# LSTM masks by broadcast transfers, the pick triggered by the output row, the output stage by tile, compress and embedding reordered

### Which function is being tuned?

```python
out = jnp.einsum('bg,egp->bep', x, weight * mask[None]) + bias      # embedding, 5000 genes
...
logits = flat_x @ router_w + router_b                               # LSTM experts, E = 8, K = 2
top_vals, top_idx = jax.lax.top_k(logits, K)
rw = jax.nn.softmax(top_vals, axis=1)
mask = (top_idx.T[:, None, :] == jnp.arange(E)[None, :, None])
expert_x = mask[..., None] * flat_x[None, None]                     # each track is a sequence
gates = xt @ Wi + h @ Wh + b                                        # scanned over the rows
c = sigmoid(f_) * c + sigmoid(i_) * tanh(g_);  h = sigmoid(o_) * tanh(c);  y = h @ Wo + bo
y = jnp.einsum('ken,nk,keno->no', mask, rw, out)
...
w = silu(k @ aw1_w + aw1_b) @ aw2_w + aw2_b                         # last layer, compress
...
zn = _l2norm(z, G * H * DV) * wz_g1                                 # last layer, output stage
h1 = silu(zn @ wz_w1 + wz_b1)
h1n = _l2norm(h1, 2 * FF) * wz_g2
out = silu(h1n @ wz_w2 + wz_b2)
```

### Which lines change?

Embedding: the tail is taken in the middle of the gene tiles, and what follows the sum runs in two halves, the first of the copies on ScalarE. LSTM: the masks are written to memory as rows and read back spread to 128 partitions, 16 steps by transfer, of which the first step waits for the first transfer alone; ScalarE copies the turned masks; the coefficients spread in two halves; POOL makes the pick of step t + 1 once the output row of group 0 of step t is there. Compress: the products for the query bias move behind the first latent products, their copies to ScalarE, the sum to the end. Output stage: work by tile, the scale of the second norm applied after the second product, its factor g2 in the copy of the transposed tiles, and its sum of squares from bn_stats.

```diff
# token_embedding
+        order = list(range(GENE_TILES))
+        order.insert(GENE_TILES // 2, GENE_TILES)
-            for n in range(GENE_TILES + 1):
+            for n in order:
...
-            nc.vector.tensor_tensor(summed[:, :, :].rearrange("p e f -> p (e f)"), acc[:, :], bias[:, :],
-                                    ALU.add).then_inc(s_sum, 1)
-            dve.wait_ge(s_swap, 1)
-            nc.vector.tensor_copy(feat[:, :, :].rearrange("p b e -> p e b"), swap[:, :, :]).then_inc(s_swapped, 1)
+            for q in range(2):
+                cols = slice(q * HALF, (q + 1) * HALF)
+                nc.vector.tensor_tensor(flat[:, cols], acc[:, cols], bias[:, cols], ALU.add).then_inc(s_sum, 1)
+            dve.wait_ge(s_swap, 2)
+            swapped_half(nc.vector.tensor_copy, 1).then_inc(s_swapped, 1)
...
# lstm_experts
+            for q in range(2):
+                half = slice(q * HALF, (q + 1) * HALF)
+                sp.wait_ge(s["mT"], q + 1)
+                sp.dma_start(mask_rows[:, half], maskT[:, half]).then_inc(s["kept"], 16)
+            sp.wait_ge(s["kept"], 32)
+            for lo in range(0, TOKENS, NEAR):          # NEAR = 16 steps * PLACES
+                sp.dma_start(maskB[:, :, lo:lo + NEAR],
+                             mask_rows[:, lo:lo + NEAR].unsqueeze(0).broadcast_to([P, TRACKS, NEAR])
+                             ).then_inc(s["rest"] if lo else s["near"], 16)
...
             def body(t, parity, first, last):
-                if first >= 2:
-
-                    pool.wait_ge(s["pickps"], t - 1)
-                nc.gpsimd.tensor_tensor(
-                    pick[:, parity, :, :], ...
+                if last:
+                    return
+
+                pool.wait_ge(h_row[0], t + 1)
+                if first >= 1:
+                    pool.wait_ge(s["pickps"], t)
+                picks(t + 1, 1 - parity)
...
-            for r in range(TRACKS):
-                act.wait_ge(s["bps"], 2 * r + 1)
-                a(maskB[:, r, 0:HALF], psG[:, 2 * r % 4, :], ACT.Copy).then_inc(s["bact"], 1)
+            for q in range(2):
+                act.wait_ge(s["mps"], q + 1)
+                a(maskT[:, q * HALF:(q + 1) * HALF], psP[0:TRACKS, q, :], ACT.Copy).then_inc(s["mT"], 1)
+            act.wait_ge(s["bothps"], 1)
+            a(bothT[:, :], psG[0:MOE, 2:4, :].rearrange("p a n -> p (a n)"), ACT.Copy).then_inc(s["bothT"], 1)
...
-            for r in range(TRACKS):
-                dve.wait_ge(s["bps"], 2 * r + 2)
-                v.tensor_copy(maskB[:, r, HALF:TOKENS], psG[:, (2 * r + 1) % 4, :]).then_inc(s["bdve"], 1)
...
-            for u in range(2 * TRACKS):
-                r, q = u // 2, u % 2
-                if u >= 4:
-                    pe.wait_ge(s["bact"] if q == 0 else s["bdve"], r - 1)
-                mm(psG[:, u % 4, :], ident16[:, r:r + 1].broadcast_to([TRACKS, P]),
-                   maskT[:, q * HALF:(q + 1) * HALF], start=True, stop=True).then_inc(s["bps"], 1)
...
# compress, TensorE: from before the transposes of the tokens to behind the products with aw2
             for g in range(GROUPS8):
                 heads_of = slice(P + g * GHEADS, P + (g + 1) * GHEADS)
                 bq = w("bq")[:, g * GHEADS:(g + 1) * GHEADS]
                 mm(psM[:, 0, heads_of], w("wk")[:, g * P:(g + 1) * P], bq, start=True, stop=True)
                 ins = mm(psM[:, 1, heads_of], w("bk")[:, g:g + 1].broadcast_to([P, P]), bq, start=True, stop=True)
+            ins.then_inc(s["kbqps"], 1)
...
# project_out, VectorE
             for i in range(TILES):
-                ins = v.tensor_scalar(hacc[:, i, :], hacc[:, i, :], rz[:, i:i + 1], float(ZDIM) ** 0.5,
-                                      ALU.mult, ALU.mult)
+                if i + 2 < TILES:
+                    normed(i + 2)                      # one scalar_tensor_tensor: hacc * rz + w1_b
+                statistics(i)                          # bn_stats of h1
...
-            o.after(v.tensor_tensor(sq[:, :, :], h1[:, :, :], h1[:, :, :], ALU.mult))
-            o.after(v.tensor_reduce(ss[:, :], sq[:, :, :], AX, ALU.add))
...
             for i in range(TILES):
-                ins = v.tensor_scalar(h1[:, i, :], h1[:, i, :], rh[:, i:i + 1], float(FF2) ** 0.5,
-                                      ALU.mult, ALU.mult)
-            o.after(ins)
-            v.tensor_tensor(h1[:, :, :], h1[:, :, :], w("g2").unsqueeze(1).broadcast_to([P, TILES, FF2]), ALU.mult
-                            ).then_inc(s["h1n"], 1)
+                dve.wait_ge(s["ops"], i // PER + 1)
+                v.scalar_tensor_tensor(out[:, i, :], psO[:, i * P:(i + 1) * P], rh[:, i:i + 1], w("w2_b"),
+                                       ALU.mult, ALU.add).then_inc(s["sum"], 1)
```

More of the change, by code:

```diff
@@ L244, in _, with swapped_half @@
                                      .broadcast_to([ROWS, EMB // 2])).then_inc(s_bias, 16)
+        def swapped_half(copy, q):
+            places = feat[:, :, :].rearrange("p b (h q e) -> p q h e b", h=2, q=2)[:, q]
+            return copy(places, swap[:, q, :, 0:PLACES // 4, :])
+        @block.scalar
+        def _(act):
+            act.wait_ge(s_swap, 1)
+            swapped_half(lambda out, ins: nc.scalar.activation(out, ins, ACT.Copy), 0).then_inc(s_swapped, 1)
         @block.vector
         def _(dve):
-            for n in range(GENE_TILES + 1):
+            for n in order:
                 if n < GENE_TILES:
@@ L258, in _ @@
             dve.wait_ge(s_used, GENE_TILES + 1)
-            nc.vector.tensor_tensor(summed[:, :, :].rearrange("p e f -> p (e f)"), acc[:, :], bias[:, :],
-                                    ALU.add).then_inc(s_sum, 1)
-            dve.wait_ge(s_swap, 1)
-            nc.vector.tensor_copy(feat[:, :, :].rearrange("p b e -> p e b"), swap[:, :, :]).then_inc(s_swapped, 1)
-            dve.wait_ge(s_back, 1)
-            nc.vector.tensor_copy(c.H[:, :, :], back[:, :, :])
+            flat = summed[:, :, :].rearrange("p e f -> p (e f)")
+            for q in range(2):
[4 more added lines that the diff above has]
+            for q in range(2):
+                tiles = slice(q * TILES // 2, (q + 1) * TILES // 2)
+                dve.wait_ge(s_back, q + 1)
+                nc.vector.tensor_copy(c.H[:, tiles, :], back[:, tiles, :])
         @block.tensor
         def _(pe):
-            for n in range(GENE_TILES + 1):
-                pe.wait_ge(s_masked, n + 1)
+            for k, n in enumerate(order):
+                pe.wait_ge(s_masked, k + 1)
                 rows = rows_of(n)
@@ L275, in _ @@
                                                rows[:, EMB + P:EMB_ROW], rows[:, lo:lo + HALF],
-                                               start=n == 0, stop=n == GENE_TILES)
+                                               start=k == 0, stop=k == GENE_TILES)
                 ins.then_inc(s_used, 1)
-            pe.wait_ge(s_sum, 1)
             pe.wait_ge(s_ident, 1)
[L281 to L286, removed]
+            for q in range(2):
+                pe.wait_ge(s_sum, q + 1)
+                for e in range(PLACES // 4):
+                    for half in range(2):
+                        rows, place = slice(half * ROWS, (half + 1) * ROWS), q * PLACES // 4 + e
+                        ins = nc.tensor.transpose(swap[:, q, half, e, :], summed[rows, place, :],
+                                                  c.ident[rows, rows])
+                ins.then_inc(s_swap, 1)
+            pe.wait_ge(s_swapped, 2)
             for i in range(TILES):
@@ L1256, in lstm_experts @@
         psP = c.ps("lstm_psP", [P, 2, HALF], st)
-        names = ("w", "large", "x", "xps", "xT", "logit", "gap", "ratio", "mask", "coef", "mps", "mT", "bps", "bact",
-                 "bdve",
-                 "bothps", "bothT", "spread", "rps", "coefR", "idb", "padded", "split", "moved", "memb", "zero", "pick",
+        mask_rows = nc.dram_tensor("lstm_mask_rows", [TRACKS, TOKENS], BF16, kind="Internal").ap()
+        names = ("w", "large", "x", "xps", "xT", "logit", "gap", "ratio", "mask", "coef", "mps", "mT", "kept", "near", "rest",
+                 "bothps", "bothT", "spread", "rps", "coefR", "padded", "split", "moved", "memb", "zero", "pick",
                  "pickps", "hsel", "out", "ord")
@@ L1267, in lstm_experts, with steps @@
         block = st.enter_context(nc.Block())
-        def steps(eng, body):
+        def steps(eng, body, rest=None):
             body(0, 0, 0, False)
             body(1, 1, 1, False)
-            with eng.Fori(1, STEPS // 2 - 1) as it:
+            with eng.Fori(1, NEAR_STEPS // 2 - 1) as it:
+                for j in range(2):
+                    body(it * 2 + j, j, 2, False)
+            if rest is not None:
+                rest()
+            with eng.Fori(NEAR_STEPS // 2 - 1, STEPS // 2 - 1) as it:
                 for j in range(2):
@@ L1278, in steps @@
             body(STEPS - 1, 1, 2, True)
+        NEAR_STEPS = 16
+        NEAR = NEAR_STEPS * PLACES
         def more(t):
@@ L1303, in _, with picks @@
```

(104 more changed lines are left out.)

65 lines of the change are left out of this document (31 added, 34 removed).

### What did one profiled run look like?

How to read it: one execution, slowest core, us unless ns; L and a number is a source line. 1 busy time by engine, 2 the same in 40 slices (tenths; PEclk the granted TensorE clock), 3 DMA queues, 4 the chain that set the end, 5 groups by cost and what they waited for, 6 DMA issues and landing times. The chain is left out here.

```text
span 2508.1 us, 51703 instructions
## 1 busy us (share of the span) xinstructions
PE 2191.6 (87%) x21876; PEld 1483.0 (59%) x21876; DVE 1324.2 (53%) x2386; ACT 920.7 (37%) x1963; POOL 419.2 (17%) x268
## 2 busy tenths in 40 slices
PE   6637768999699999757689999999999999999994
PEld 1112326888334444535467777777777777777774
DVE  6859764444555555265345454444544455444553
ACT  0025122222255555206234444344444444444441
POOL 0020041111001011022213122121211212111110
PEclk9959888999699999879689999999999999999997
DMA  9700022220200000000300100000000000100000
GB/s 393 331 8 0 21 83 76 70 70 12 87 1 0 0 0 0 15 27 1 131 1 1 54 1 20 35 20 34 1 20 35 20 34 1 54 1 1 1 1 9
DMA packets 16372, 104.85 MB, mean 42 GB/s; under 512 B 2628, under 2 KB 3652, under 8 KB 8512
## 3 DMA queue, kind: packets, MB, share of 16 engines
q1 hardware_dynamic: 16200, 102.23, 11.0%
HBM read 84.90 MB, written 0.52 MB: 34 GB/s over the span
## 5 line engine op out<-in xcount | busy, mean ns | idle before, releaser
L2552 PE MATMUL gh_psH<-gh_w,gh_zT 128*128 128x256 f32 x2048 | 517.5, 386 | 3.2 <-DVE gh_zT L2491 2.4
L2552 PEld LDWEIGHTS gh_psH<-gh_w,gh_zT 128*128 128x128 f32 x2048 | 359.2, 190 | 88.7 <-issue 54.2
L2385 POOL TENSOR_TENSOR gh_p<-gh_p,gh_tot 128x1600 f32<-128x1600 f32 x64 | 183.2, 2863 | 955.6 <-DVE gh_tot L2483 955.6
L2439 ACT ACTIVATE gh_pT<-gh_psR 100x512 f32<-100x512 f32 x256 | 146.8, 596 | 398.7 <-PE gh_psR L2611 398.7
L2481 DVE TENSOR_REDUCE gh_tot<-gh_p 128x16 f32<-128x1600 f32 x64 | 116.5, 1820 | 291.9 <-ACT gh_p L2446 291.9
L2569 PE MATMUL gh_psR<-g_xT,gh_qkv 128*128 128x128 f32 x2048 | 248.9, 280 | 11.4 <-issue 6.5
L2569 PEld LDWEIGHTS gh_psR<-g_xT,gh_qkv 128*128 128x128 f32 x2048 | 247.1, 195 | 16.5 <-issue 9.2
L2432 ACT ACTIVATE gh_qT<-gh_psR 128x512 f32<-128x512 f32 x256 | 152.7, 597 | 98.5 <-PE gh_psR L2569 98.5
L2471 DVE TENSOR_REDUCE gh_top<-gh_psS 128x16 f32<-128x1600 f32 x64 | 116.7, 1824 | 118.8 <-PE gh_psS L2593 118.8
L2611 PE MATMUL gh_psR<-ident,gh_p 128*100 128x128 f32 x1024 | 146.4, 276 | 8.5 <-ACT gh_v L2421 8.5
L1511 PE MATMUL lstm_psG<-lstm_w,lstm_hT 128*32 128x512 f32 x1024 | 143.8, 595 | 0.9 <-ACT lstm_hT L1346 0.5
(11 more groups left out here) (492 smaller groups left out, 3611.3 us busy)
## 6 DMA issues: line engine op xcount, KB each, us to landing
gene_ring<-in_genes SPq DMA_DIRECT2D x39, 1120.0 KB, 11.9
gh_w<-in_g_w SPq DMA_DIRECT2D x8, 2048.0 KB, 8.0
delta_y_rolled<-delta_y SPq DMA_DIRECT2D x32, 448.0 KB
gh_qkv<-in_g_qkv SPq DMA_DIRECT2D x8, 1161.0 KB, 5.1
lstm_w<-in_lstm SPq DMA_DIRECT2D x1, 4608.0 KB, 14.7
g_pre<-in_g_pre SPq DMA_DIRECT2D x1, 1600.0 KB, 6.4
delta_w<-in_delta SPq DMA_DIRECT2D x1, 1408.0 KB, 7.1
switch_w<-in_switch SPq DMA_DIRECT2D x1, 1240.0 KB, 6.1
```

What stands on the lines that cost most here:

```text
L2385: nc.gpsimd.tensor_tensor(PR[:, b, :, :, :], PR[:, b, :, :, :], tot[:, b, :, :].unsqueeze(3).broadcast_to([P, SPANS, 4, LATENT]), ALU.mult ...
L2439: rounds(t, k, SPANS, lambda r, bank: a(PT[:, r, :, :].rearrange("p a b -> p (a b)"), bank[0:LATENT, :], ACT.Copy))
L2552: ins = mm(psH[:, 0:FF2], zT[:, h, :, :].rearrange("p r t -> p (r t)"), W1[:, t.out_group, h, :], start=h == 0, stop=h == GHEADS - 1)
```

### How fast was the old version?

| what | before |
|---|---|
| median of 3 runs | 2512.93 us |
| the profiled execution, its own time | 2509.92 us |
| its span in the profile | 2508.1 us |
| mean granted TensorE clock | 0.933 of full |
| PE, DVE, ACT, POOL busy | 87%, 53%, 37%, 17% |
| last embedding product of the mask with gene rows (the tail, 8 rows) | 116.12 to 118.39 us |
| embedding from its bias sum to the end of the copy to H | 120.51 to 128.00 us |
| spread masks: 16 copies on ScalarE, 16 on VectorE | 678.2 to 692.1 us, 597 and 691 ns each |
| LSTM output rows, first and last | 698.2 and 1006.6 us, 128 in 64 steps |
| compress: input tiles normed on VectorE; turned on TensorE | 1202.72 to 1204.86; from 1215.68 us |
| output stage of the last layer | 2466.27 to 2504.27 us |

### Faster or slower?

New time over old: 0.9736, so faster.

The kernel after takes 2447.41 us, the median of 4 runs from 2440.03 to 2448.81, beside 2512.23 us for the kernel before (4 runs, 2509.39 to 2514.26). The ratio is 0.9736, with a 95% interval of 0.9717 to 0.9755: 64.8 us less. The profiled execution took 2448.27 us with a span of 2446.5 us, 61.6 us less than the span before.

A forecast was written before the change was run, and what follows sets the result against it. The kernel was taken as one chain of stages on one core, so a shorter stage shortens the run. Savings of 15 + 12 + 19.5 + 4 + 4 = 54.5 give 2458; with 2 held back, 2460 us, range 2449 to 2476.

The forecast's parts named there:

- the term for the LSTM steps: LSTM steps: POOL's pick, started by the output row, falls into VectorE's idle time; 0.2 us in 64 steps, 12 us saved.
- LSTM preparation, forecast 15: Ahead of the LSTM steps: 32 products and 32 copies go, first mask transfer lands with the coefficients; 15 us saved.
- Output stage, forecast 19.5: Output stage, 38 us: passes overlap by tile, three vanish, transposes and second product skip the norm wait; 19.5 us saved.
- Compress, forecast 4: Compress: 6.7 us of products move behind; later products meet the slow clock, bias sum ends the stage; 4 us saved.
- Embedding, forecast 4: Embedding: the 2.3 us tail product leaves the end and halves save 2 more; 4 us saved.
- The 2 us held back: LSTM: 2 us kept back for the clock at the first steps and the pick touching the next VectorE product.
- The way in which it might have ended slower: LSTM masks: 512-byte pieces, over 25 us a transfer, hold and stall steps, pick still delaying; about 2524 us; slower 0.02.

### Why was the prediction right in kind and too small in size?

The forecast was 2460 us, by a sum of 54.5 us of which 2 were held back; the kernel came out at 2447.4, with 64.8 us gone. The main cause of the outcome is what the forecast named: three large gains on the single chain of stages, the output stage (18.7 us in the trace), the LSTM steps (16.3 us) and the LSTM preparation (14.5 us), with compress (5.3) and the embedding (3.8) behind.

- **The step that failed is the term for the LSTM steps.** The forecast had POOL's pick, the small product that makes the selection matrix of a step, run beside a gate product of VectorE and lengthen it, and gave 0.2 us in each of 64 steps, put down as 12 us, for starting it later. Measured were 16.3. For the trigger alone the term was right: with the old trigger put back, and all else of the change kept, the steps were 12.5 us longer, and with only the new trigger on the kernel before they were 12.6 us shorter. The mechanism too: the gate product read 0.49 us with the old trigger and 0.28 with the new one, and leaving 62 of the 64 picks out saved nothing more. The other 3.9 us come from a part of the change that the forecast gave nothing for. Before, from some point on, one half step (one group's part of a step) in two steps lasted 2.66 us instead of 2.51, with four bias products on TensorE at 0.57 us instead of 0.40. That was still so with the new trigger alone (2.46 instead of 2.30), and was gone in every kernel with the rest of the change, also in the one with the masks made by products and in the one with the step loop in one piece; no run had both. What removes it stays open.
- **LSTM preparation, forecast 15.** Measured 14.5. The masks put back on products cost 8.5 of it; the remaining 6.0 are the reordering ahead of them. The forecast had the first transfer landing 26 to 28 us into the stage, just as the coefficients are ready, and with it the first masked input came at 28.5. The coefficients were ready earlier than it said: their copy starts 22.7 us into the stage instead of 28.4, and VectorE then waited 5.45 us for the transfer, which took 9.2 us for 1 MB. So the total was right, but the transfer alone ends the stage; by that wait, a faster one could have gained some 5 us more (an estimate).
- **Output stage, forecast 19.5.** Measured 18.8 for the chain, 38.0 to 19.2 us. With the new arithmetic but whole-stage waits it took 28.4 us, so passes that vanished and a norm taken off the chain gave 9.6 and the overlap by tile 9.2. The last 32 products took 5.34 us where they had taken 3.84, as the granted clock was 0.67 there instead of 1.00.
- **Compress, forecast 4.** Measured 5.3. With the 32 bias products put back first the stage took 6.6 us more, close to the 6.7 counted. The forecast counted the bias sum at the end as a loss, and left out that the same 1.22 us leave VectorE's chain in the middle. The slow clock for the later products came as feared (3.58 us instead of 1.93), but the reason given, that the bias products had moved behind, is not borne out: with them first the later ones ran slow as well, and of seven traced kernels with the order of after six had them slow and one fast.
- **Embedding, forecast 4.** Measured 3.8; no run takes it apart.
- **The 2 us held back** for a slow clock at the first steps and for the pick touching the next product were not needed: without the picks the time was the same, and from the first masked input to the first output row the kernel took 6.2 us after and 6.0 before.

That makes 4.1 us for the five terms and 2 for the reserve. Another 3.0 us are in stretches that the change does not touch, and about 3 are between the profiled execution and the medians; no step of the forecast answers for these 6 us, without which the time would have been about 2453.6 and inside the range. The runs of the kernel after lie between 2440.0 and 2448.8 us, all just below the range given, which began at 2449. The way in which it might have ended slower, mask transfers so slow that they stall the steps, did not arise: the three later mask transfers landed at most 17.3 us after their issue, the last of which was at 672.4 us, and VectorE never waited for them.

### What carries over to other kernels?

An instruction off the chain is not free when it runs beside one on it: 0.4 us of POOL work made one VectorE product 0.21 us longer in nearly every step, 12.5 us in all, and cost nothing when started in VectorE's own wait, so look for a product whose two uses have different durations and see what runs next to the longer one. When a scale can move behind a product, the norm that makes it leaves the chain; that and three passes less brought 9.6 us, as much as pipelining the stage by tile (9.2). Check a gain of a few microseconds on the stage and not on the whole: stretches that an edit does not touch moved by up to 4.5 us between traces.

### What did the runs show of the hardware?

- **POOL and VectorE held each other up.** With the old trigger the pick took 497 ns in the median and started while VectorE's cell product was running; with the new one 403 ns. The tile view (duration ns min/median/max, first and last start) of the picks before:

```profile
L1309 POOL TENSOR_TENSOR lstm_pick<-lstm_w,lstm_coefR x64: 402/497/502, 678.0 to 998.9; 128x128 f32<-128x128 f32 x64
```

and after:

```profile
L1342 POOL TENSOR_TENSOR lstm_pick<-lstm_w,lstm_coefR x64: 402/403/406, 666.9 to 964.4; 128x128 f32<-128x128 f32 x64
```

  Both lose when they meet, POOL 0.09 us and VectorE 0.21 us in the product that starts while the pick runs. The Trainium skill, in "SBUF — State Buffer", section "SBUF: two separate sides", says that a VectorE operation with two SBUF inputs and a GpSimd operation that reads SBUF contend for one pair of ports, which the first to start holds for its whole instruction. These traces agree in which instructions lose, and not in the size: before, the recorded spans of the pick and of the two VectorE products overlap by 0.24 and 0.34 us, more than the 0.09 and 0.21 us lost. With the pick started by the new cell, recorded spans overlapped by 0.12 us with no cost. Spans on POOL are recorded only roughly, so no run here settles the size.
- **The granted clock of the same instructions differs from trace to trace.** The LSTM's last products had 0.77 after and 0.93 in the kernel with the masks by products, 28.6 against 24.1 us. From the last output row to the next layer three of the ten traces took 28.9 to 29.0 us, one 26.2 and six 23.0 to 24.6, among them two kernels whose LSTM is that of after to the letter (24.4). Each kernel was traced once, so this may as well change from one execution of a kernel to the next. Sixteen products of compress took 3.58 us after, in a stretch granted 0.50 (the 1.2 GHz level), and 1.93 us, granted 1.00, in the kernel with the masks by products. Ahead of them TensorE had the same products and the same wait of 2.54 us for ScalarE in both; no run isolates what chose the level.
- **A broadcast transfer of 1 MB took 9.2 us where one of 1.16 MB took 5.2 in the median.** It consists of pieces of 512 bytes, one for each partition and track; the other has longer pieces. No run here changed the size of the pieces, so that they are the reason is not shown.
